# Edge attention in one pass over tile slots, against two passes over pair slots

### What does this kernel compute?

```python
h = jnp.maximum(_layernorm(x), 0.0)
ee = edge_attr_64 @ W_edge.T
m = h @ W_n2m.T
q, k, v = (reshape(m @ W.T + b, heads) for W, b in ((Wq, bq), (Wk, bk), (Wv, bv)))
e = (ee @ We.T).reshape(-1, HEADS, OUTC)
kj = k[src] + e
alpha = jnp.einsum('ehc,ehc->eh', q[dst], kj) * scale
amax = jax.ops.segment_max(alpha, dst, num_segments=n)
expa = jnp.exp(alpha - amax[dst])
asum = jax.ops.segment_sum(expa, dst, num_segments=n)
msg = (v[src] + e) * (expa / (asum[dst] + 1e-16))[..., None]
out = jax.ops.segment_sum(msg, dst, num_segments=n)
...
```

### What was edited?

The attention becomes two passes over the 186 pair slots. The first gathers the rows of k and v of 333 tiles, projects the edge attributes beside them, adds both, multiplies with the queries, and collects the scores of all edges in SBUF; v+e goes to HBM, in slots (`ve_store`). One-hots are made on ScalarE there (Relu(1 - Square(difference))). Between the passes the exact maximum of each segment is found on the transposed scores, by scans along the edges of a tile and across tiles, with walls of -1e30 between segments that are prepared at the start. The second pass reads v+e back, weighs it with the exponentials, and sums it by one-hots made on GpSimd; nothing is gathered and no sum is rescaled. The edge projection leaves the first relational pass, whose new form is `gather_sum`. The test whether the edges are sorted, and the sort where they aren't, go by node instead of by window of 16 nodes; the tables for tile slots go from the setup.

```diff
-    e_store = dram("e_store", (P, 2 * PAIRS, DM))
+    ve_store = dram("ve_store", (P, PSLOTS, 2, DM))
+    breaks_store = dram("breaks_store", (4, TGROUPS * GT, P))
...
+                    c.step(v.memset(differs[:, :, 0:1], 0.0))
+                    c.link(v.tensor_tensor(differs[:, :, 1:], dst[:, :, 1:], dst[:, :, 0:P - 1], ALU.not_equal))
+                    for k in range(CH):
+                        c.step(v.tensor_tensor_scan(breaks[:, k, :], ones[0:TQ, :], differs[:, k, :], 0.0, ALU.mult, ALU.add))
+                    c.step(v.memset(walls[:, 0:CH, 0:1], NEG))
+                    c.step(v.tensor_scalar(walls[:, 0:CH, 1:], differs[:, :, 1:], NEG, None, ALU.mult))
+                    c.step(v.memset(walls[:, CH:2 * CH, P - 1:], NEG))
+                    c.link(v.tensor_scalar(walls[:, CH:2 * CH, 0:P - 1], differs[:, :, 1:], NEG, None, ALU.mult))
+                    c.step(v.tensor_scalar(walls[:, 2 * CH:3 * CH, :], breaks[:, :, :], NEG, None, ALU.mult))
+                    for k in range(CH):
+                        c.step(v.tensor_scalar(walls[:, 3 * CH + k, :], breaks[:, k, :], breaks[:, k, P - 1:], -NEG, ALU.subtract, ALU.mult))
+                    c.after()
+                    v.sem_inc(walls_ready, 1)
...
-    def pace_pairs(sp, load=None, loaded=None):
+    def pace_pairs(sp, load=None, loaded=None, used=None):
         before = passes[0]
         def free(g):
             if g >= PRING:
                 end = sp.value_load(pair_ends[0:1, g - PRING:g - PRING + 1], min_val=1, max_val=PSLOTS)
-                sp.wait_ge(slot_summed, end + before * PSLOTS)
+                if used is None:
+                    sp.wait_ge(slot_summed, end + before * PSLOTS)
+                else:
+                    sp.wait_ge(used, end)
                 sp.sem_inc(pair_freed, 1)
...
-    def gather_sum_and_project_edges(table, column):
...
+    def gather_sum(table, column):
...
+            @block.tensor
+            def _(pe):
+                needed = slot_needs(pe, 0)
+                for s in range(PSLOTS):
+                    sum_slot(pe, s, needed, WC)
+                    if s + 1 < PSLOTS:
+                        needed = slot_needs(pe, s + 1)
+                    for k in counted_at(s):
+                        count_edges(pe, k)
...
-    def attention():
...
+    def attention(w_e):
...
+        SPILL = 4
+        spills = -(-PSLOTS // SPILL)
+        def done_by(g):
+            return min((g + 1) * GT // 2 + NB - 2, PSLOTS - 1)
...
                 @block.sync
                 def _(sp):
+                    def pace(source):
+                        def load_attrs(g):
+                            j = 2 * g % (2 * PRING)
+                            n = min(2 * g + 2, TILES) - 2 * g
+                            sp.dma_start(radial[:, j:j + n, :], pair_of_rows(source, g, slice(0, DR))).then_inc(edge_in[g % PRING], 16)
+                        def attrs_loaded(g):
+                            sp.wait_ge(edge_in[g % PRING], edge_count(g))
+                        pace_pairs(sp, load_attrs, attrs_loaded, used=kve_ready)
+                    from_sorted(sp, pace)
...
                 @block.gpsimd
                 def _(pool):
+                    gather_rows(pool, kv_table, 1)
                 @block.tensor
                 def _(pe):
+                    def turn_onehot(s):
+                        pe.wait_ge(hot_ready, s + 1)
+                        if s >= 2:
+                            pe.wait_ge(turned_copied, s - 1)
+                        for j in range(2):
+                            ins = pe.transpose(ps[:, s % 2, j * P:(j + 1) * P], onehot[:, 2 * s % RING + j, :], ident[:, :])
+                        ins.then_inc(turned, 1)
+                    def turn_attrs(s):
+                        pe.wait_ge(attrs_picked, s + 1)
+                        if s:
+                            pe.wait_ge(attrs_copied, s)
+                        pe.transpose(ps[:, 2, 0:P], attrs[:, s % 2, :], ident[:, :]).then_inc(attrs_turned, 1)
+                    def spread_queries(s, at):
+                        pe.wait_ge(turned_copied, s + 1)
+                        if s >= 2:
+                            pe.wait_ge(prod_ready, s - 1)
+                        q = slot_queries[:, at, 0:DM].rearrange("p o c -> p (o c)")
+                        for j in range(2):
+                            ins = pe.matmul(ps[:, 6 + s % 2, j * DM:(j + 1) * DM], onehot_t[:, s % 4, j * P:(j + 1) * P], q, start=True, stop=True)
+                        ins.then_inc(queried, 1)
+                    def project_attrs(s):
+                        pe.wait_ge(attrs_copied, s + 1)
+                        if s >= 2:
+                            pe.wait_ge(kve_ready, s - 1)
+                        pe.matmul(ps[:, 4 + s % 2, 0:2 * DM], attr_t[:, s % 2, :], w_e[:, :], start=True, stop=True).then_inc(projected, 1)
+                    def turn_scores(g):
+                        pe.wait_ge(collected, done_by(g) + 1)
+                        if g:
+                            pe.wait_ge(scores_copied, g)
+                        pe.transpose(ps[:, 3, 0:P], scores_of(g), ident[:, :]).then_inc(scores_turned, 1)
...
+                    for k in range(PSLOTS):
+                        if k + 2 < PSLOTS:
+                            turn_onehot(k + 2)
+                            turn_attrs(k + 2)
+                        if k + 1 < PSLOTS:
+                            project_attrs(k + 1)
+                            spread_queries(k + 1, at)
+                        if k + 2 < PSLOTS:
+                            at = slot_block_of(pe, k + 2)
+                        for g in range(TGROUPS):
+                            if done_by(g) + 4 == k:
+                                turn_scores(g)
...
                 @block.scalar
                 def _(act):
+                    def measure_apart(s):
+                        if s >= 2:
+                            act.wait_ge(hot_ready, s - 1)
+                        for j in range(2):
+                            act.activation(apart[:, s % 2, j * P:(j + 1) * P], iota[:, :], ACT.Square, bias=pair_local[:, s, j:j + 1],
+                                           scale=-1.0).then_inc(apart_ready, 1)
+                    def make_onehot(s):
+                        act.wait_ge(apart_ready, 2 * s + 2)
+                        if s >= PRING:
+                            act.wait_ge(turned, s - PRING + 1)
+                        act.activation(onehot[:, 2 * s % RING:2 * s % RING + 2, :].rearrange("p j e -> p (j e)"), apart[:, s % 2, :], ACT.Relu,
+                                       bias=ones[:, 0:1], scale=-1.0).then_inc(hot_ready, 1)
+                    def copy_turned(s):
+                        act.wait_ge(turned, s + 1)
+                        if s >= 4:
+                            act.wait_ge(queried, s - 3)
+                        act.copy(onehot_t[:, s % 4, :], ps[:, s % 2, 0:2 * P]).then_inc(turned_copied, 1)
+                    def pick_attrs(s):
+                        needed = act.value_load(pair_needed[0:1, s:s + 1], min_val=1, max_val=PAIRS)
+                        place = (needed - 1) & (PRING - 1)
+                        act.wait_ge(pair_landed, needed + before * PAIRS)
+                        if s >= 2:
+                            act.wait_ge(attrs_turned, s - 1)
+                        act.copy(attrs[:, s % 2, :], radial[:, bass.ds(place * 2, 2), :].rearrange("p j c -> p (j c)")).then_inc(attrs_picked, 1)
+                    def copy_attrs(s):
+                        act.wait_ge(attrs_turned, s + 1)
+                        if s >= 2:
+                            act.wait_ge(projected, s - 1)
+                        act.copy(attr_t[:, s % 2, :], ps[:, 2, 0:P]).then_inc(attrs_copied, 1)
+                    def copy_scores(g):
+                        act.wait_ge(scores_turned, g + 1)
+                        act.copy(alpha_t[:, g, :], ps[:, 3, 0:P]).then_inc(scores_copied, 1)
+                    def spill(n):
+                        first, last = n * SPILL, min((n + 1) * SPILL, PSLOTS)
+                        act.wait_ge(kve_ready, last)
+                        at = n % 2 * SPILL
+                        act.dma_start(ve_store[:, first:last, :, :].rearrange("p s j c -> p (s j) c"),
+                                      kve[:, at:at + last - first, :, 1, :].rearrange("p s j c -> p (s j) c")).then_inc(spilled[n % 2], 16)
...
+                    for k in range(PSLOTS):
+                        if k + 4 < PSLOTS:
+                            measure_apart(k + 4)
+                        if k + 3 < PSLOTS:
+                            pick_attrs(k + 3)
+                        if k + 2 < PSLOTS:
+                            copy_attrs(k + 2)
+                            copy_turned(k + 2)
+                        if k + 3 < PSLOTS:
+                            make_onehot(k + 3)
+                        if k >= SPILL and k % SPILL == 0:
```

(199 more changed lines are left out.)

625 lines of the change are left out of this document (208 added, 417 removed).

### What did one profiled run look like?

One profiled execution on the slowest core, in us unless ns is written; L12 is line 12 of the kernel. 1 busy time (PEld: TensorE's weight loads), 2 busy tenths in 40 slices (PEclk: granted clock), 3 DMA queues, 4 the chain that ended last, 5 costly groups with the idle time before them and its releaser, 6 DMA issues. The chain is left out here.

```text
span 2823.6 us, 59868 instructions
## 1 busy us (share of the span) xinstructions
PE 2355.2 (83%) x11561; PEld 1682.2 (60%) x11562; DVE 1998.1 (71%) x5848; ACT 821.4 (29%) x2996; POOL 1382.2 (49%) x1735
## 2 busy tenths in 40 slices
PE   3897898888897999996899899899986159986996
PEld 2453555554345777775788888888885035543553
DVE  3323888888225777776699999999998365544555
ACT  0122555554121111111244444444443021000001
POOL 0003777775104777772599899899994010000000
PEclk9998999999898999998899999999998589998998
DMA  3234878875236888873333333333331202221211
GB/s 114 90 134 167 248 243 253 243 242 187 99 149 212 243 242 238 238 238 98 98 90 88 86 89 88 88 88 89 89 86 44 64 11 53 60 58 35 61 46 37
DMA packets 275578, 361.83 MB, mean 128 GB/s; under 512 B 76907, under 2 KB 215347, under 8 KB 269632
## 3 DMA queue, kind: packets, MB, share of 16 engines
q1 hardware_dynamic: 159824, 153.19, 17.4%
q0 software_dynamic: 48864, 133.50, 17.0%
q10 hardware_dynamic: 66720, 73.24, 8.1%
HBM read 250.35 MB, written 110.13 MB: 128 GB/s over the span
## 5 line engine op out<-in xcount | busy, mean ns | idle before, releaser
L687 POOL DMA_INDIRECT ring<-table,tile_index x666 | 639.4, 960 | 614.4 <-POOLq L1397 392.3
L757 PE MATMUL ps<-ring,onehot 128*128 x1488 | 412.9, 400 | 60.5 <-SPq L712 31.7
L1223 POOL DMA_INDIRECT ring<-kv_table,cur x352 | 347.3, 987 | 134.4 <-ACT cur L718 73.0
L1269 PEld LDWEIGHTS ps<-ident,alpha 128*128 128x128 f32 x2816 | 371.2, 191 | 18.7 <-DVE alpha L1334 4.4
L1269 PE MATMUL ps<-ident,alpha 128*128 128x128 f32 x2816 | 372.9, 276 | 3.7 <-DVE alpha L1334 3.7
L799 ACT ACTIVATE code_hot<-iota_s,count_code 128x321 bf16<-128x321 f32 x492 | 248.6, 561 | 370.1 <-DVE counts L823 227.3
L757 PEld LDWEIGHTS ps<-ring,onehot 128*128 128x128 f32 x1488 | 261.2, 192 | 156.5 <-issue 123.3
L1465 PE MATMUL ps<-w_rel,rel_tt 128*128 128x512 f32 (+1 forms) x720 | 302.9, 576 | 0.3 <-DVE rel_tt L1483 0.2
L782 DVE TENSOR_TENSOR sums<-ps,sums 128x257 f32 (+1 forms) x372 | 206.4, 555 | 108.9 <-PE ps L762 90.6
L823 DVE SCALAR_TENSOR_TENSOR counts<-counts,count_keep,ps 128x321 uint16<-128x321 uint16 x492 | 268.1, 545 | 16.2 <-DVE counts L823 0.5
L1624 DVE TENSOR_TENSOR sums<-count_in 128x512 f32<-128x512 uint16 x200 | 222.0, 1124 | 30.4 <-PE ps L1570 29.3
(11 more groups left out here) (241 smaller groups left out, 3938.7 us busy)
## 6 DMA issues: line engine op xcount, KB each, us to landing
features<-in_edge_attrs SPq DMA_DIRECT2D x166, 256.0 KB, 3.9
table<-ring SPq DMA_DIRECT2D x40, 1024.0 KB, 3.9
count_store<-counts ACTq DMA_DIRECT2D x123, 321.0 KB, 3.8
count_in<-count_store SPq DMA_DIRECT2D x320, 80.2 KB, 1.9
e_in<-e_store SPq DMA_DIRECT2D x352, 64.0 KB
e_store<-h ACTq DMA_DIRECT2D x41, 512.0 KB, 3.6
ring<-table,tile_index POOLq DMA_INDIRECT x666
h<-in_edge_attrs ACTq DMA_DIRECT2D x20, 512.0 KB
```

The costliest lines, as they stand in the source:

```text
L687: pool.indirect_dma_start(ring[:, t % (2 * PRING), 0:table.shape[1]], None, table, bass.IndirectOffsetOnAxis(ap=tile_index[:, column, t:t ...
L757: ins = pe.matmul(ps[:, s % BANKS, 0:width], onehot[:, 2 * s % RING + j, :], ring[:, at, 0:width].rearrange("p o c -> p (o c)"), start=j = ...
L1223: pool.indirect_dma_start(ring[:, j, 0:2 * DM], None, kv_table, bass.IndirectOffsetOnAxis(ap=cur[:, j:j + 1], axis=0)).then_inc(tile_got[j ...
L1269: ins = pe.matmul(bank[:, head * P:(head + 1) * P], alpha[:, t.of(8), head:head + 1].to_broadcast([P, P]), ident[:, :], start=False, stop= ...
```

### What were the times without the change?

| | before |
|---|---|
| median of three runs | 2826.65 us |
| the profiled execution: time, span of its trace | 2825.37 us, 2823.6 us |
| TensorE matmul busy | 2355.2 us (83%) |
| TensorE weight load busy | 1682.2 us (60%) |
| VectorE busy | 1998.1 us (71%) |
| ScalarE busy | 821.4 us (29%) |
| GpSimd busy | 1382.2 us (49%) |
| DMA | 361.83 MB, mean 128 GB/s |
| mean granted TensorE clock | 0.948 |

### What was predicted before the run?

VectorE bound the attention before; after, gathers were to pace its first pass. Attention at about 667 us (135 less) and near 25 us off the first relational pass made -160 us: 2667 us, between 2600 and 2735.

### Did it help?

The edit cost 10.6% of the run time.

The changed kernel takes 3125.04 us (median of four runs, 3123.83 to 3129.23), the kernel before 2826.41 us beside it: a ratio of 1.106, 95% interval 1.1041 to 1.1079. It is 10.6% slower, where 5.6% faster was forecast.

What follows compares the result with a forecast made beforehand.

Steps and rivals of the forecast that it cites:

- The first pass, put at 425 us: First attention pass: 333 gathers need about 408 us, ScalarE 338 us; pass 425 us, plus 12 for filling and draining.
- the sum by gathers: First attention pass, GpSimd: 959 ns a gather plus 68.2 us for 257, so 1.22 us each; 333 need about 408 us.
- The slower side: Whole kernel ends slower, chance 0.04: first pass locks step, second at 1.6 us a slot; attention about 890, kernel about 2890 us.
- a lockstep in the first pass: First attention pass: add, score and one-hot released by one another, at 3 us a slot instead of 2.3.
- The second pass, put at 1.1 us a slot: Second attention pass: VectorE's works, two register loads and GpSimd's one-hots give about 1.1 us a slot, 186 slots 205 us.
- The works of VectorE: Second attention pass: VectorE weighs 256 columns in about 480 ns and adds 132 in 278 ns.
- the two register loads: Second attention pass, VectorE: two register loads a slot, counted within about 1.1 us a slot without a price of their own.
- GpSimd's two one-hots: Second attention pass: GpSimd makes two one-hots a slot in near 0.8 us.
- Between the passes: Scans and carries between attention passes: some 40 short VectorE works, about 12 us, and as much again for waits: 25 us.
- The first relational pass: First relational pass, paced by its gathers: removing the projection gives back only their waits for buffers, near 25 us in all.
- The half clock of TensorE: Both attention passes, rival raised after the measurement: TensorE's lowered clock, mean 0.58 and 0.50, sets the pace; no chance given.

### Why was the prediction wrong?

**The main cause.** The changed kernel is 299 us slower because its first attention pass takes 785 us instead of about 430. In that pass SyncE announces that a pair of tiles has landed only after it has freed the buffer for the pair six ahead, which waits for the last use of the pair two back; ScalarE asks for its pair three slots early and, by its order of work, holds up what that use needs. Each pair then costs a full round through SyncE, ScalarE, TensorE and VectorE, about 4.7 us. With four pairs of reading ahead instead of six, and nothing else changed, that pass took 426.5 us and the kernel 2767.23 us, some 2% below the kernel before. No run kept six pairs ahead and only put the announcement before the freeing; that the order of the two does the harm is read from the code and from SyncE's waits (450.8 of 600 us for VectorE's add). The second cause is in the second pass: VectorE's queue spends about 1.03 us a slot on two register loads, which fetch the places of a slot's weights and node block. With the places fixed in the program instead, that pass fell from 322 to 221 us and the kernel by 102.6 us. With both edits it took 2668.37 us. Of the 458 us by which the forecast of 2667 us fell short, 348 lie in the first pass, 117 in the second and 3 between them; 11 us more than forecast were saved outside the attention.

**The first pass, put at 425 us and 12 for filling and draining, paced by its gathers.** This is the step that failed: right about the work, wrong about the step from work to time. GpSimd's 333 gathers were busy for 315 us, ScalarE for 343 us and VectorE for 272 us, but the pass took 785 us, because the prediction added up each engine's work and did not follow who releases whom. The code had all that was needed: the order in `pace_pairs` (free six ahead, then announce), eight buffers, and ScalarE's order (attributes of slot k+3 before those of slot k+2). In the relational passes the same order stands, and TensorE's waits for the signal came to 58.1 us over both of them together; there TensorE asks for a pair only when it is to sum it. It became a circle when a reader asked three slots ahead and the use that frees the buffer lay behind that reader. Once the circle was open, the pass took 426.5 us, and the sum by gathers, put at 1.22 us each, held: from one start to the next they took a mean of 1.26 us.

**The slower side, given 1 in 25.** The prediction named a lockstep in the first pass and a slow second pass, at 3 and 1.6 us a slot, and a kernel of 2890 us. What came is of that kind, at 4.2 and 1.7 us a slot, but by another chain: the prediction had add, score and one-hot release one another, and the trace has SyncE's signal that a pair has landed, which it does not name, while the score is not in the circle. The chance was too low, and the size too small: after each add come the signal, four works of ScalarE, three transposes, a projection and the next add in a row.

**The second pass, put at 1.1 us a slot.** A mis-sized term: it took 1.71 us. The works of VectorE came out at 0.43 and 0.30 us, against 0.48 and 0.28 forecast, but the forecast leaves only 0.34 us for the two register loads and gives no price for them. The trace of the kernel before had their price, at the load of the node block in the relational passes:

```profile
L768 DVEq TENSOR_LOAD <-pair_blocks x372: 298/310/1629, 258.1 to 1298.4; - x186
L768 DVEq FUSED_REGOPS  x372: 190/190/190, 258.5 to 1298.7; - x186
L768 DVEq SEQ_ASSERT  x372: 23/23/39, 258.7 to 1299.3; - x186
```

310 + 190 + 23 = 523 ns; twice that and 0.76 us of work are 1.81 us, near the 1.71 us measured. The Trainium skill ("DMA: Bandwidth & Descriptors", section "Latency and other measured facts") gives `tensor_load` a floor of about 600 ns. The trace of the changed kernel is below it, with 304 ns for the TENSOR_LOAD itself and 517 ns with the register work behind it, and the measurement decides. GpSimd's two one-hots were put at 0.8 us and took 1.32 us (1.23 us with the loads gone), so 1.1 us a slot was out of reach in any case: with GpSimd busy for 219 of 222 us the pass took 221 us, not 205.

**What held.** Between the passes 28 us against 25. The first relational pass, freed of the edge projection, saved 19 us between its first and last gather, against 25. Another 13 us went ahead of the attention. They lie just behind that last gather: from its start to the first matmul of the next projection 30.3 us passed before (692.3 to 722.6 us) and 15.2 us after the change (673.2 to 688.4), and 2 of these 15 us are lost again further on. In 11 of the 15 the last slots were still being summed: the last sum starts at 709.7 us before and at 680.0 after. The prediction counted only what the gathers waited for.

**The half clock of TensorE** looked like a rival and did not hold the pass. The mean granted clock was 0.58 in the first pass, mostly the 1.2 GHz level, where TensorE's transposes waited 329.3 us for ScalarE's one-hots; with the circle open, and the same matmuls, they waited 121.6 us and the clock was 0.95, mostly the 2.4 GHz level. The low clock does lengthen the round. From the first transpose to the start of the add it is 2.06 us with six pairs ahead:

```profile
1703.61 0.69 PE L1112 MATMUL ps<-ident,onehot 128*128 128x128 f32 x2 [2.18 <-ACT onehot L1186]
...
1705.67 0.69 DVE L1265 TENSOR_TENSOR kve<-ring,ps 128x512 f32<-128x512 f32 x1 [3.37 <-PE ps L1134]
```

With four pairs ahead it is 1.29 us:

```profile
1602.53 0.44 PE L1112 MATMUL ps<-ident,onehot 128*128 128x128 f32 x2 [0.93 <-ACT onehot L1186]
...
1603.82 0.69 DVE L1265 TENSOR_TENSOR kve<-ring,ps 128x512 f32<-128x512 f32 x1 [0.93 <-PE ps L1134]
```

By that, 0.77 of the 4.78 us of this round are the clock's, and 167 rounds of 4.0 us would still take some 670 us. That is an estimate; no run held the clock up with the circle closed. In the second pass, at a mean of 0.50, VectorE waited 14.8 us for TensorE and 175 us for nothing that the profile records, and those 175 us went with the register loads.

### What carries over to other kernels?

When a helper that paces loads gets a new reader, follow one item round every queue: who announces it, what that queue waits for before it does, and whether the reader's own order of work holds up that wait. Reading further ahead can cost time where the announcement stands in the same queue behind the freeing of a later buffer; here fewer pairs ahead (four, not six, of eight) gave 358 us. And price what a queue does between instructions, such as register loads, from the trace's rows. In the profile it shows only as "issue", idle time in which the engine waits for nothing that is recorded: VectorE, busy for 41% of the second pass, was still what ended last there.

### What was not expected of the hardware?

- A slot of two register loads costs VectorE's queue 1.03 us, more than the 0.73 us of its two works, and the engine's own rows show it only as "issue". The Trainium skill ("Perfetto Trace Analysis", section "Identifying the Most-Contended Engine") takes the occupancy of VectorE as a fair measure of how close it is to roofline. Here it misled: VectorE was occupied for 132.61 of 323 us and GpSimd for 235.78, and yet taking VectorE's loads away gave 101 us.
- On GpSimd a comparison of 128x128 with a number for each partition took a median of 603 ns (mean 673), against a median of 414 ns (mean 421) for a product of 128x132 in the kernel before.
- Where no buffer was waited for, two gathers on GpSimd followed each other at 1.25 us (0.95 us, and 0.30 us between). So it was at a DMA share of 0.57 in the first relational pass after the change, 0.81 in the second, and 0.70 in the attention with four pairs ahead.
